# Newton rounds of a norm on GpSimd, down splits behind the first router, and down products three slots earlier

### Which function is being tuned?

```python
x = x + attn0(layernorm(x))            # 16 heads of 16 in fp16, blocks of 64
x = x + ffn0(layernorm(x))             # a shared and 8 routed experts, top 2, hidden 176
x = x + attn1(layernorm(x))            # 16 heads of 128
x = x + ffn1(layernorm(x))             # 8 experts, top 2, hidden 128
# ffn0, E = 8, TOP_K = 2
logits = x @ Wr + br + rb
top_v, top_i = top_k(sigmoid(logits), TOP_K); top_v = top_v / sum(top_v)
out = swiglu(x, shared) + sum_e swiglu(x, Wg[e], Wu[e], Wd[e]) * w[:, e]
```

### What does the change do?

The Newton rounds of the first half's norm leave VectorE: it makes the seed between the two maxima of slot 20, GpSimd does three rounds of four operations (VectorE had three rounds of three) ahead of the splits of experts 6 and 7, and VectorE normalizes between the maxima of slot 21. GpSimd's splits of the down weights wait for the first three hidden blocks. The second half's shared expert goes from slot 41 to 40, and all behind it by one slot. The down products go from slots 35 to 42 to slots 32 to 39; tile 0's transposes use banks 0 and 1 instead of 4 and 5 and wait for the last exponentials of attention 0. One semaphore replaces three for GpSimd's constants.

```diff
-CHAINS = [5, 7]
+CHAINS = [5, 6]
-DOWN_SLOTS = {VALUES_AT[1] + 1 + N_GROUPS * t + g: (t, g) for t in range(2) for g in range(N_GROUPS)}
+DOWN_SLOTS = {VALUES_AT[1] - 2 + N_GROUPS * t + g: (t, g) for t in range(2) for g in range(N_GROUPS)}
+def pool_newton(pool, chain, y, x, sq):
+
+    chain.step(pool.tensor_tensor(sq, y, y, ALU.mult))
+    chain.done()
+    chain.step(pool.tensor_tensor(sq, sq, x, ALU.mult))
+    chain.done()
+    chain.step(pool.tensor_scalar(sq, sq, -0.5, 1.5, ALU.mult, ALU.add))
+    chain.done()
+    chain.step(pool.tensor_tensor(y, y, sq, ALU.mult))
     chain.done()
...
-    b_ps_t = [bank[4 + i][:].rearrange("p (k n) -> p k n", n=P) for i in range(2)]
+    def b_ps_t(t, g):
+
+        return bank[(0 if t == 0 else 4) + g % 2][:].rearrange("p (k n) -> p k n", n=P)
...
             if e == GU_BEFORE_NORM:
+                pool.wait_ge(b_seeded, 1)
+                for _ in range(3):
+                    pool_newton(pool, chain, *(ln[n][:, 0:2] for n in ("rstd", "var", "sq")))
+                pool.sem_inc(b_rooted, 1)
                 pool.wait_ge(b_xn_ready, 2)
...
+        pool.wait_ge(b_hid_ready, 3)
         for g, k in enumerate(GROUPS):
             pool.wait_ge(bdn_hi_made, g + 1)
...
             if n == VALUES_AT[0] + 3:
-                norm[0][2]()
+                rsqrt_seed(dve, chain, *(ln[k][:, 0:2] for k in ("rstd", "var", "sq")))
+                dve.sem_inc(b_seeded, 1)
+            if n == VALUES_AT[0] + 4:
+                dve.wait_ge(b_rooted, 1)
+                norm[0][4]()
...
-            if n == VALUES_AT[0] + 3:
-                norm[0][3]()
-                norm[0][4]()
...
         if t == 0:
-            pe.wait_ge(b_hid_ready, BANKS_LATE)
+            pe.wait_ge(a_probs_ready, 2 * UNITS0)
```

More of the change, by code:

```diff
@@ L514, in preln_stack @@
     w16_ready, wo16_ready, bias_rows_ready = sem("w16_ready"), sem("wo16_ready"), sem("bias_rows_ready")
-    ident_h_made, pads_cleared, masks_made = sem("ident_h_made"), sem("pads_cleared"), sem("masks_made")
+    pool_consts = sem("pool_consts")
+    IDENT_H_MADE, PADS_CLEARED, MASKS_MADE = 1, 2, 3
+    b_seeded, b_rooted = sem("b_seeded"), sem("b_rooted")
     a_xn_ready, a_xT_ps, a_xT_ready = sem("a_xn_ready"), sem("a_xT_ps"), sem("a_xT_ready")
@@ L594, in a_turn_probs, with a_pool @@
                              transpose=True).then_inc(a_turned[a_slot(n)], 16)
-    def a_pool(pool):
-        chain = Chain(pool, consts_made)
+    def a_pool(pool, chain):
         make_identity(pool, chain, ident_h[:])
@@ L601, in a_pool @@
         chain.done()
-        pool.sem_inc(ident_h_made, 1)
+        pool.sem_inc(pool_consts, 1)
         chain.step(pool.memset(ones16[:], 1.0))
@@ L607, in a_pool @@
         chain.done()
-        pool.sem_inc(pads_cleared, 1)
+        pool.sem_inc(pool_consts, 1)
         pool.wait_ge(a_b_loaded, 16)
@@ L617, in a_pool @@
         chain.done()
-        pool.sem_inc(masks_made, 1)
+        pool.sem_inc(pool_consts, 1)
         pool.wait_ge(a_wo_loaded, 32)
@@ L701, in a_scalar @@
         act.activation(wo16[:], wo_in[:], ACT.Copy).then_inc(wo16_ready, 1)
-        act.wait_ge(pads_cleared, 1)
+        act.wait_ge(pool_consts, PADS_CLEARED)
         for g in range(G0):
@@ L786, in a_vector @@
         rsqrt_newton(dve, chain, rs[:], rs_var[:], rs_sq[:])
-        dve.wait_ge(pads_cleared, 1)
+        dve.wait_ge(pool_consts, PADS_CLEARED)
         dve.wait_ge(rot_ready, 1)
@@ L848, in a_tensor @@
     def a_tensor(pe):
-        pe.wait_ge(ident_h_made, 1)
+        pe.wait_ge(pool_consts, IDENT_H_MADE)
         pe.wait_ge(q_cleared, 1)
         a_keep_clock(pe, 14, q_pad[:, 0].rearrange("p b c d -> p (b c d)"))
-        pe.wait_ge(pads_cleared, 1)
+        pe.wait_ge(pool_consts, PADS_CLEARED)
         pe.wait_ge(bias_rows_ready, 1)
@@ L879, in a_tensor @@
                 last.then_inc(qkT_ps, 1)
-        pe.wait_ge(masks_made, 1)
+        pe.wait_ge(pool_consts, MASKS_MADE)
     def a_turn_keys(pe, p):
@@ L1014, in b_high_down, with b_pool_prep @@
         act.activation(bdn_hi[:, k.start:k.stop, :], bdn_raw[:, k.start:k.stop, :], ACT.Copy).then_inc(bdn_hi_made, 1)
-    def b_pool_prep(pool):
+    def b_pool_prep(pool, chain):
         pool.wait_ge(bsh_loaded, 16)
@@ L1063, in b_high_hT @@
         k = GROUPS[g]
-        act.activation(b_hT[0][:, k.start:k.stop, :], b_ps_t[g % 2][:, 0:len(k), :], ACT.Copy).then_inc(hT_hi, 1)
+        act.activation(b_hT[0][:, k.start:k.stop, :], b_ps_t(t, g)[:, 0:len(k), :], ACT.Copy).then_inc(hT_hi, 1)
     def b_first_silu(act, n):
@@ L1126, in b_low_hT @@
         k = GROUPS[g]
-        dve.tensor_tensor(b_hT[1][:, k.start:k.stop, :], b_ps_t[g % 2][:, 0:len(k), :],
+        dve.tensor_tensor(b_hT[1][:, k.start:k.stop, :], b_ps_t(t, g)[:, 0:len(k), :],
                           b_hT[0][:, k.start:k.stop, :].bitcast(F32), ALU.subtract).then_inc(hT_lo, 1)
@@ L1337, in b_transposes @@
         for k in GROUPS[g]:
-            last = pe.transpose(b_ps_t[g % 2][:, k - GROUPS[g].start, :], b_hid[:, t % 3, k * P:(k + 1) * P], ident[:])
+            last = pe.transpose(b_ps_t(t, g)[:, k - GROUPS[g].start, :], b_hid[:, t % 3, k * P:(k + 1) * P], ident[:])
         last.then_inc(hT_ps, 1)
@@ L2368, in _ @@
         def _(pool):
-            a_pool(pool)
-            b_pool_prep(pool)
+            chain = Chain(pool, consts_made)
+            a_pool(pool, chain)
+            b_pool_prep(pool, chain)
             for h in range(HIGH_EARLY):
```

### Where does the old version spend its time?

One profiled execution on the slowest core, in us unless ns is written; L12 is line 12 of the kernel. 1 busy time (PEld: TensorE's weight loads), 2 busy tenths in 40 slices (PEclk: granted clock), 3 DMA queues, 4 the chain that ended last, 5 costly groups with the idle time before them and its releaser, 6 DMA issues.

```text
span 359.9 us, 6774 instructions; the slowest of 8 cores (359.1 to 359.9 us)
## 1 busy us (share of the span) xinstructions
PE 325.9 (91%) x2191; PEld 269.6 (75%) x2191; DVE 281.8 (78%) x764; ACT 241.1 (67%) x537; POOL 166.0 (46%) x146
## 2 busy tenths in 40 slices
PE   7878765796999999988999999999999999898995
PEld 2356444685889999865888898888898888785885
DVE  5889979785566737979888888988888988746886
ACT  2778772482236324867888888888888778876842
POOL 4289767032005100265556664457664519222544
PEclk9999999698699999999999999999999999999999
DMA  6999334244500000176752222334421212000001
GB/s 117 312 287 261 89 78 91 56 75 128 158 0 3 1 2 3 37 171 174 175 149 58 58 60 59 89 89 118 117 59 42 53 37 61 0 2 0 1 3 58
DMA packets 27430, 29.97 MB, mean 83 GB/s; under 512 B 17954, under 2 KB 19204, under 8 KB 27268
## 3 DMA queue, kind: packets, MB, share of 16 engines
q1 hardware_dynamic: 27396, 29.55, 32.2%
HBM read 17.48 MB, written 0.52 MB: 50 GB/s over the span
## 4 chain that ended last, share of the span: by engine, by line
PE 65%; DVE 17%; ACT 7%; issue 4%; DMA 3%; SPq 1%; POOL 0%; DVEq 0%; POOLq 0%; ACTq 0%
PE bank L1815 11%; PE bank L1899 9%; PE bank L1930 8%; PE bank L1950 6%; PE bank L1323 6%; PE bank L1865 6%; PE bank L1917 5%; PE bank L1351 5%; DVE a_nmax L811 3%; PE bank L2316 2%; ACT a_probs L722 2%; DMA a_scales<-in_a 2%; PE bank L1338 2%; DVE b_hid L1147 1%; DVE c_cross L1688 1%
## 5 line engine op out<-in xcount | busy, mean ns | idle before, releaser
L1552 POOL TENSOR_TENSOR c_turn<-c_raw,cosT 128x512 f32<-128x512 f32 (+1 forms) x32 | 45.0, 1408 | 90.2 <-ACT c_raw L1582 81.7
L1510 POOL TENSOR_TENSOR c_w_lo<-c_w_raw,c_high 128x512 fp32r<-128x512 f32 x32 | 49.4, 1554 | 45.6 <-ACT c_high L1504 45.6
L1930 PE MATMUL bank<-c_pT,c_v 128*128 128x512 f32 (+2 forms) x192 | 46.4, 354 | 0.0
L1815 PE MATMUL bank<-c_xT,c_high 128*128 128x512 f32 (+2 forms) x160 | 44.4, 365 | 0.4 <-issue 0.4
L1899 PE MATMUL bank<-c_qkT 128*128 128x128 f32 (+3 forms) x128 | 40.5, 437 | 4.1 <-issue 3.6
L722 ACT ACTIVATE a_probs<-bank,a_nmax 128x128 f16<-128x128 f32 (+1 forms) x64 | 31.6, 527 | 14.7 <-DVE a_nmax L811 14.1
L265 DVE CUSTOM_DVE_ANT_0 bank<-bank,causal 128x128 f32<-128x128 f32 (+1 forms) x64 | 30.9, 502 | 11.7 <-PE bank L1899 11.7
L1323 PE MATMUL bank<-b_gu_hi,b_xT 128*128 128x352 f32 x128 | 37.0, 344 | 1.3 <-DVE b_hid L1147 1.3
L1599 ACT ACTIVATE c_probs<-bank,c_nmax 128x128 f32<-128x128 f32 (+1 forms) x64 | 33.8, 528 | 6.4 <-DVE c_nmax L265 4.9
L1706 DVE TENSOR_TENSOR c_qkT<-c_turn,c_cross 128x512 f32<-128x512 f32 (+1 forms) x32 | 34.2, 1068 | 0.9 <-issue 0.3
L1734 DVE TENSOR_TENSOR c_pT<-bank,c_pT 128x512 fp32r<-128x512 f32 (+1 forms) x64 | 30.7, 480 | 4.1 <-ACT c_pT L1613 4.1
(11 more groups left out here) (287 smaller groups left out, 867.9 us busy)
## 6 DMA issues: line engine op xcount, KB each, us to landing
c_cross<-c_raw SPq DMA_DIRECT2D x60, 128.0 KB, 2.3
c_w_raw<-in_c SPq DMA_DIRECT2D x2, 2048.0 KB, 17.4
c_w_raw<-in_c SPq DMA_DIRECT2D x4, 1024.0 KB, 6.3
b_gu_raw<-in_b SPq DMA_DIRECT2D x2, 1408.0 KB, 12.0
b_dn_raw<-in_b SPq DMA_DIRECT2D x1, 1664.0 KB, 18.6
d_up_raw<-in_d SPq DMA_DIRECT2D x4, 256.0 KB, 2.9
d_dn_raw<-in_d SPq DMA_DIRECT2D x4, 256.0 KB, 2.8
xres<-x SPq DMA_DIRECT2D x4, 128.0 KB, 2.9
```

What stands on the lines that cost most here:

```text
L1510: pool.tensor_tensor(head_low(h)[:, cols], head_raw(h)[:, cols], head_high(h)[:, cols].bitcast(F32), ALU.subtract).then_inc(w_lo, 1)
L1552: pool.tensor_tensor(turn[:, j, cols], raw[:, h % 2, j, cols], cosT[:, cols], ALU.mult).then_inc(qk_cos[j], 1)
L1815: last = pe.matmul(dst[:, tokens], head_part(a, h, at + c * HD1, HD1), c_xT[m][:, c, tokens], start=(k == 0), stop=(k == 3 * NC - 1))
L1930: last = pe.matmul(c_ps_z[:, j * P:S], v[a][:, (h // 2) % 2, j, (h % 2) * HD1:(h % 2 + 1) * HD1], c_pT[m][:, T_AT[j]:T_AT[j + 1]], start=( ...
```

### How long did it take before?

| what | value |
| --- | --- |
| median of 3 runs | 361.16 us |
| the profiled execution: its time, its span | 361.6 us, 359.9 us |
| busy: PE, DVE, ACT, POOL | 325.9, 281.8, 241.1, 166.0 us |
| chain that ended last, share of the span | PE 65%, DVE 17%, ACT 7%, issue 4%, DMA 3% |
| first norm's seed done (L154), normed rows done (L196) | 44.9, 48.0 us |
| longest wait of PE from 50 to 150 us (L920, for a_probs of L722) | 4.8 us |
| last values of attention 0 (L952) | 86.25 us |
| transposes of the second half's normed rows (L1304) | 100.32 us |
| second half's shared expert starts (L1323) | 103.44 us |

### What did the forecast say?

VectorE was taken to bound the first router, and half-clock PE on down products the turn from attention 0 to the second half's experts. Terms -3.3 + 1.3 - 1.0 - 4.5 = -7.5 gave 353.7 us; predicted 353.9, range 350.5 to 357.7.

### Did it help?

Change in run time: -1.1%.

The changed kernel takes 357.54 us (median of 4 runs, 356.98 to 357.75) against 361.2 us before. The ratio of the runs is 0.9885, with a 95% interval of 0.9854 to 0.9916, which is 4.2 us of 361.2 (3.0 to 5.3). The profiled execution took 356.98 us, with a span of 355.2 us on its slowest core. The kernel before was run again beside the experiments and took 361.79 us there (median of 13; 361.7 us beside the last pair, median of 14); the ratios of the experiments are to those runs.

A forecast was written before the change was run, and what follows sets the result against it.

The forecast's parts named there:

- The router's gain: First router: with GpSimd's splits behind it, three SBUF-only VectorE operations fall to about 0.2, 0.3, 0.3 us, gaining 3.3 us.
- the clock behind it: Behind the first router: PE's idle stretch shrinks from 4.8 to some 1.5 us, removing part of the low clock, 1 us.
- The Newton rounds on GpSimd: First half's norm: twelve chained operations take about 4.2 us, normed rows come at 49.8 instead of 48.0; cost 1.3 us.
- the third: Attention 0 to second half's experts: earlier down products keep the clock up, two slots fewer behind the transposes; gain 4.5 us.
- the strongest way to a slower end: GpSimd's chain takes 6 us or more, splits hit hidden blocks, down products delay second half's outputs: 362.5 us; slower 0.05.

The follow-up runs named there:

- the last pair: Kernel before without the second router's ranks and weights: 361.34 us; the same with down products three slots and second half one slot earlier: 358.3 us.

### Why the forecast had the sign right and the size nearly twice too large

The change made the kernel 4.2 us faster (ratio 0.9885, interval 0.9854 to 0.9916; 361.2 to 357.54 us by medians, which alone would make 3.7 us). The forecast was 353.9 us, 7.3 us faster, and the measured time lies at the very end of its range (350.5 to 357.7).

The main cause of the gain is one line: GpSimd's splits of the down weights wait until the first router is done. Alone it took the kernel before from 361.79 to 358.14 us, 3.7 us. It acts on operations of VectorE that touch SBUF alone. A 128x16 operation with one input and two 128x128 comparisons took 1.23, 2.14 and 0.81 us beside the splits, and 0.17, 0.28 and 0.28 without them. Each of the three ended within 0.2 us after the split beside which it had started (splits of 2.36, 2.37 and 0.77 us, ending at 55.43, 60.08 and 60.82 us; operations ending at 55.47, 60.24 and 60.97 us). So they waited for the whole of GpSimd's instruction. The Trainium skill, page "SBUF — State Buffer", section "SBUF: two separate sides", gives a reason: VectorE's operations in a two-port mode, or with two inputs in SBUF against a GpSimd instruction that reads SBUF, need a pair of ports that GpSimd uses too, and the one that comes second waits for the whole instruction of the other. The times of the ends agree. Not every operation on SBUF alone is caught: the reciprocal of 128x16, one input, took 0.25 us beside the splits and 0.25 without them. VectorE's operations that read one input from PSUM weren't lengthened either: the 128x176 product took 0.34 us beside the splits before and 0.34 without them after.

Point by point:

- The router's gain was forecast as 3.3 us, and 1.0 us more for the clock behind it, 4.3 together. The router became 3.4 us shorter, and the splits alone gave 3.7 us in time. This held. PE's wait in the router shrank from 4.8 to 2.4 us, not to 1.5, and the clock behind it rose (0.62 to 0.81 before, 0.82 to 1.00 with the splits alone, from 63 to 72 us). It gave 1.0 us up to the last maximum of attention 0, of which nothing that can be measured was left at the last values.
- The Newton rounds on GpSimd were forecast to cost 1.3 us. With them back on VectorE, and the rest as changed, the kernel took 356.39 us instead of 357.54, 1.2 us by the ratios, with overlapping intervals. The size held, the way there didn't, and that the two agree is in part luck. The operations were 0.275 us apart, not 0.35 (which was read from operations of 128x128; these are 128x2), so the rows came at 49.3 us, not 49.8. But PE, idle meanwhile, came back at half clock (0.50 from 50 to 55 us on the slowest core, where it had been 1.00), which the sum did not have, and the second logits were then 1.96 us later than with the rounds on VectorE, by the mean of the cores. What the half clock costs at the end is open. With ten more matmuls to keep PE busy through the wait, the logits came 1.15 us earlier and the kernel was no faster (358.06 us). But in that run the last DMA that turns probabilities took 4.20 us in the mean of the cores instead of 2.43, with a 16 KB instruction fetch under way beside it on all eight. With the rounds back on VectorE the same hit three of eight cores, the slowest among them (5.17 us). So both runs may show less than the rounds and the half clock cost.
- The step that failed is the third: "Two slots of down work fewer stand behind the transposes of the normed rows, about 1.85 us each at full clock, and the norm starts a little earlier: 4.5 us." With the down products three slots earlier as the only change, the kernel gained 1.6 us (361.79 to 360.16). The down products that left the place behind the second half's shared expert had filled PE's wait for the second router. Without them PE stands idle for 1.5 us until VectorE has the weights and the first hidden blocks (1.52 us on all eight cores, up to 107.57 us on the slowest), so 3.6 us of work less (two groups, from 105.53 to 109.14 us before) shortened the stretch from the shared expert to the last down product by 2.0 us, from 38.0 to 36.0. With the second router's ranks and weights left out, the same move shortens it by 3.0 us, from 37.9 to 34.9, and gains 3.0 us of time instead of 1.6 (2.7 instead of 1.7 us by the mean span of the cores over all runs), while the short router gains nothing by itself (0.9993, 0.9967 to 1.0019). That accounts for half of what the term lacked.
- The rest was lost ahead of the shared expert, as the traces show; no run isolates it. First, the groups that moved into slots 33 and 34 stand on PE ahead of the last values of attention 0. With the move alone VectorE read these 1.34 us after the last turned probabilities had landed, where it was 0.42 us in the kernel before, and so 0.76 us later than before (0.91 us in the pair with the short router), though the last maximum was only 0.11 us later. Second, the clock did rise to 1.00 from 88 to 96 us (0.50 to 0.62 before), but this shortened PE's work and not the norm's path. The second half's outputs stood behind more down products (4.26 us after the last values instead of 2.91), the normed rows were done 13.36 us after the last values instead of 13.49, and PE now waited 1.41 us for them on every core, where it had not waited before. From the last values to the shared expert it took 15.6 us instead of 16.5. So -0.8, +0.9 and +2.0 us make 2.1 us at the last down product, where the forecast had 4.5.

The parts add up: -1.02% for the splits, -0.43% for the down products and +0.33% for the Newton rounds make -1.12%, and -1.15% was measured; as each part is uncertain by 0.2 to 0.4%, so close an agreement is luck, but no effect of the parts on each other can be seen. Of the strongest way to a slower end, the collision of the moved splits with the hidden blocks did not come to pass, as those read PSUM, and GpSimd's chain took 3.3 us and not 6. That the earlier down products would hold up the second half's outputs did come to pass, by 1.35 us.

### What carries over to other kernels?

Before work is moved out of a stretch in which an engine is fully busy, ask which wait it fills there: an engine that shows no idle time can still be in front of a latency that only the filler hides. Here the second router cost nothing as long as down products stood beside it, and 1.5 us when they had gone. And before it is moved into a place where an engine waits for a transfer, ask how long the moved piece is: here PE was still busy with it when the transfer landed.

A short operation of VectorE that takes many times its usual duration, and ends when an instruction of GpSimd ends, is a collision, and to order the two costs a single wait. A chain of tiny dependent operations should go to the engine with the shorter step (0.20 us on VectorE, 0.275 on GpSimd, which also needs four in place of three), unless the other engine has work to do meanwhile; here it only waited.

A run without a gain is not yet a rival refuted. Follow the gain from landmark to landmark, and where it vanishes look at what else was under way: here one DMA, with an instruction fetch beside it, took 1.8 us longer, and the logits had gained 1.15.

### What did the runs show of the hardware?

- Chained operations of 128x2 start 0.275 us apart on GpSimd (busy 0.19 us each) and 0.20 us apart on VectorE (busy 0.16 us).
- Small operations of VectorE on SBUF alone that started beside a GpSimd subtraction of 128x1024 (2.36 us) ended within 0.2 us after it: 1.23 us instead of 0.17, 2.14 instead of 0.28. A reciprocal of 128x16 beside the same subtractions took 0.25 us as ever.
- The DMAs that turn probabilities are lengthened when a 16 KB or 8 KB instruction fetch of the same core is under way. In one profiled execution each of the eight kernels here, from the fourth turn of each core on, the 1497 turns with no such transfer beside them took 2.28 to 2.45 us. All 308 turns that took longer, up to 5.18 us, had one beside them. Another 51 had one and took no longer. Why the fetch lengthens them was not tried.
- Where the fetch falls depends on the program. The one nearest to the last turn started at 92.6 to 95.3 us in the kernel before, at 83.5 to 85.9 us in the changed kernel, 0.3 to 1.6 us after the last turn had landed on each core, and inside the last turn on all cores with ten matmuls more.
- With the down products moved, the granted clock from 88 to 96 us rose from 0.50 to 0.62, by the core, to 1.00, yet the stretch from the last values to the second half's shared expert, which holds it, became only 0.9 us shorter (15.6 us instead of 16.5), as PE then waited for other engines.
